# An adaptive-norm mixer and mixture of experts on one core: mixer order, shared pairs, and return scatters that add into two planes

### What does this kernel compute?

```python
h = layernorm(x) * (1 + ca) + sa
x = x + ga * (scan(h @ W_in.T) @ W_out.T + bias)     # state = d*state + (1-d)*seg
h = layernorm(x) * (1 + cb) + sb                     # flat: T = 2048 tokens
scores = sqrt(softplus(h @ router_w.T))
_, idx = top_k(scores + expert_bias, 4)
topv = scores[idx] / sum(scores[idx])
out = sum over the 4 picked experts e of topv[e] * swiglu_e(h)
out = out + swiglu_shared(h)
return x + gb * out
```

### Which lines change?

The return scatters now add to what lies in DRAM. Two planes of one row a token are zeroed early in the kernel; tiles go to the planes by turns, and each scatter waits for the last but one, which went to the same plane. A row's destination is the token alone, so one column replaces 32 in each sent row (289 words for 320). All eight shared batches come before the routed pairs. Six groups of fills, not five, come before the wait for the last send. The last stage adds two rows a token in place of four: VectorE for four batches, TensorE, by identity matmuls, for the other four, and GpSimd for none. In the mixer, the projection, ScalarE's first scaling, the first norm's statistics and the second gate's rows change places in the order, and the first batch's choice of experts moves from the end of its step into the next.

```diff
-    ROW = D + 2 * E
+    ROW = D + E + 1
+    PLANES = 2
-    LATE = 2
-    FIRST_FILLS = 5
-    EARLY = B - LATE
+    FIRST_FILLS = 6
+    EARLY = B
-    POOL_SUMS = (1, 3, 5)
+    PE_SUMS = (1, 3, 5, 7)
...
-    y_dram = nc.dram_tensor("expert_out_dram", (T * K, D), fp32, kind="Internal").ap()
-    y_t = y_dram.rearrange("(t p k) d -> p t (k d)", p=P, k=K)
+    y_dram = nc.dram_tensor("expert_out_dram", (T * PLANES, D), fp32, kind="Internal").ap()
+    y_t = y_dram.rearrange("(t p n) d -> p t (n d)", p=P, n=PLANES)
...
-            g = scored_at(s - 1)
-            return None if g == 0 else g
+            return scored_at(s - 1)
...
-            sp.wait_ge(zeroed, 1)
+            sp.wait_ge(zeroed, 2)
             sp.dma_start(zero_dram, packed[:, 0, :]).then_inc(zero_stored, 16)
+            sp.dma_start(y_dram.rearrange("(p m) d -> p m d", p=P),
+                         rows[:, NT - 1:NT, 0:D].to_broadcast([P, NT * PLANES, D])).then_inc(y_zeroed, 16)
             sp.wait_ge(zero_stored, 16)
...
                 for g in range(G):
                     t = G * r + g
+                    if t < PLANES:
+                        pool.wait_ge(y_zeroed, 16)
+                    else:
+                        pool.wait_ge(y_sent[(t - PLANES) % YR], 16 * ((t - PLANES) // YR + 1))
                     pool.indirect_dma_start(y_dram, bass.IndirectOffsetOnAxis(ap=goes[:, t % YR:t % YR + 1], axis=0),
-                                            yo[:, t % YR, :], None, bounds_check=T * K - 1, oob_is_err=False)\
+                                            yo[:, t % YR, :], None, bounds_check=T * PLANES - 1, oob_is_err=False,
+                                            compute_op=ALU.add)\
                         .then_inc(y_sent[t % YR], 16)
-            for b in POOL_SUMS:
-                q = slice(TPB * b, TPB * (b + 1))
-                pool.wait_ge(y_ld[b], 16)
...
+                if batch(s + 1):
+                    act.wait_ge(xhT_ps, s + 2)
...
-                if s == 3:
+                if s == 5:
                     gate_rows()
                 if chosen_at(s) is not None:
                     choose(chosen_at(s))
...
-                if scored_at(s) == 0:
-                    choose(0)
...
-                then(dve.tensor_tensor(chosen[:, :, :, :], rows_meta[:, u:u + G, :, :],
...
+                dve.tensor_tensor(goes[:, v:v + G], rows_dest[:, u:u + G], bar[:, t:t + G], ALU.add).then_inc(goes_ok, 1)
+                then(dve.tensor_tensor(chosen[:, :, :], rows_w[:, u:u + G, :], tile_is[:, t:t + G, :], ALU.mult))
+                dve.tensor_reduce(sel[:, u:u + G], chosen[:, :, :], AX.X, ALU.add).then_inc(sel_ok, 1)
...
-                then(dve.tensor_tensor(y_all[:, q, 0:2 * D], y_all[:, q, 0:2 * D], y_all[:, q, 2 * D:4 * D], ALU.add))
-                then(dve.tensor_tensor(sums[:, q, :], y_all[:, q, 0:D], y_all[:, q, D:2 * D], ALU.add))
-                then(dve.tensor_tensor(sums[:, q, :], sums[:, q, :],
-                                        gate_b[:, b:b + 1, :].to_broadcast([P, TPB, D]), ALU.mult))
+                gate = gate_b[:, b:b + 1, :].to_broadcast([P, TPB, D])
+                if b in PE_SUMS:
+                    n = PE_SUMS.index(b)
+                    dve.wait_ge(ysum_ps, n + 1)
+                    then(dve.tensor_tensor(sums[:, q, :], bank[n][:, :].rearrange("p (t d) -> p t d", t=TPB), gate,
+                                           ALU.mult))
+                else:
+                    dve.wait_ge(y_ld[b], 16)
+                    then(dve.tensor_tensor(sums[:, q, :], y_all[:, q, 0:D], y_all[:, q, D:2 * D], ALU.add))
+                    then(dve.tensor_tensor(sums[:, q, :], sums[:, q, :], gate, ALU.mult))
                 dve.tensor_tensor(sums[:, q, :], sums[:, q, :], rows_of(b), ALU.add).then_inc(sum_ok, 1)
...
+            for n, b in enumerate(PE_SUMS):
+                q = slice(TPB * b, TPB * (b + 1))
+                pe.wait_ge(y_ld[b], 16)
...
+                for k in range(PLANES):
+                    ins = pe.matmul(bank[n][:, :].rearrange("p (t d) -> p t d", t=TPB), ident[:, :],
+                                    y_all[:, q, k * D:(k + 1) * D], start=(k == 0), stop=(k == PLANES - 1))
+                ins.then_inc(ysum_ps, 1)
```

More of the change, by code:

```diff
@@ L134, in adaln_block @@
         r0, r1, r2, r3, r4, r5 = (sb(f"r{n}", [P, GT, E], fp32) for n in range(6))
-        score, kept, order_, place = (sb(n, [P, GT, E], fp32) for n in ("score", "kept", "order", "place"))
+        score, kept, place = (sb(n, [P, GT, E], fp32) for n in ("score", "kept", "place"))
         key = sb("key", [P, GT, E + 4], fp32)
@@ L165, in adaln_block @@
         hidT = mix_room[:, 6, :].rearrange("p (u g n) -> p u g n", u=2, g=G)
-        chosen = sb("chosen", [P, G, 2, E], fp32)
-        sel = sb("sel", [P, XR, 2], fp32)
+        chosen = sb("chosen", [P, G, E], fp32)
+        sel = sb("sel", [P, XR], fp32)
         goes = sb("goes", [P, YR], i32)
         y_sh = h2T[:, :, :, :].rearrange("p t c n -> p t (c n)")
-        rows_dest = rows[:, :, D:D + E]
-        rows_w = rows[:, :, D + E:ROW]
-        rows_meta = rows[:, :, D:ROW].rearrange("p t (v e) -> p t v e", v=2)
+        rows_w = rows[:, :, D:D + E]
+        rows_dest = rows[:, :, D + E]
         free = w32[:, 0:E, :, :].rearrange("p e h d -> p (e h d)")
-        y_all = free[:, 0:NT * K * D].rearrange("p (t n) -> p t n", t=NT)
-        sums = free[:, NT * K * D:NT * (K + 1) * D].rearrange("p (t n) -> p t n", t=NT)
+        y_all = free[:, 0:NT * PLANES * D].rearrange("p (t n) -> p t n", t=NT)
+        sums = free[:, NT * PLANES * D:NT * (PLANES + 1) * D].rearrange("p (t n) -> p t n", t=NT)
         bank = [ctx.enter_context(nc.psum_tensor(f"bank{n}", [P, 512], fp32)) for n in range(8)]
@@ L203, in adaln_block @@
                              "slots_ok", "meta_ok"))
-        sent, ends_ok, zeroed, zero_stored = (sem(n) for n in ("sent", "ends_ok", "zeroed", "zero_stored"))
+        sent, ends_ok, zeroed, zero_stored, y_zeroed, dest_ok = (
+            sem(n) for n in ("sent", "ends_ok", "zeroed", "zero_stored", "y_zeroed", "dest_ok"))
         filled = [sem(f"filled{h}") for h in range(E // FILLS)]
@@ L212, in adaln_block @@
         y_ld = [sem(f"y_ld{n}") for n in range(B)]
-        pool_step, base_ok, sum_ok, pool_ok = (sem(n) for n in ("pool_step", "base_ok", "sum_ok", "pool_ok"))
+        base_ok, ysum_ps, sum_ok = (sem(n) for n in ("base_ok", "ysum_ps", "sum_ok"))
         out_stored = sem("out_stored")
@@ L248, in shared_batch @@
         def shared_batch(j):
-            if j < EARLY:
-                return j
-            return j - RP if j >= EARLY + RP else None
+            return j if j < EARLY else None
         def routed(j):
-            return j - EARLY if EARLY <= j < EARLY + RP else None
+            return j - EARLY if j >= EARLY else None
         @block.sync
@@ L279, in _ @@
                   .then_inc(ld_experts, 16)
-                if b == 3:
+                if b == 5:
                     sp.wait_ge(gate_ok, 1)
@@ L283, in _ @@
                       .then_inc(gate_stored, 16)
-                if b == 5:
+                if b == 6:
                     sp.wait_ge(gate_stored, 16)
@@ L330, in _ @@
             for b in range(B):
[L331 to L334, removed]
+                sp.wait_ge(sum_ok, b + 1)
                 sp.dma_start(out_t[:, TPB * b:TPB * (b + 1), :], sums[:, TPB * b:TPB * (b + 1), :])\
@@ L352, in _ @@
             pool.iota(part_i[:, :], pattern=[[0, 1]], base=0, channel_multiplier=1).then_inc(consts, 1)
-            for a, b in GROUPS:
-                pool.iota(dest_i[:, TPB * a:TPB * b], pattern=[[K * P + K, TPB * (b - a)]], base=K * P * TPB * a + K,
-                          channel_multiplier=K).then_inc(consts, 1)
+            pool.iota(dest_i[:, :], pattern=[[PLANES * P, NT]], base=0, channel_multiplier=PLANES).then_inc(consts, 1)
             pool.iota(first_i[:, :], pattern=[[SPAN, E]], base=0, channel_multiplier=0).then_inc(consts, 1)
@@ L359, in _ @@
             pool.memset(packed[:, 0, :], 0).then_inc(zeroed, 1)
+            pool.memset(packed[:, NT - 1, 0:D], 0).then_inc(zeroed, 1)
             pool.dma_start(rt_T[:, :, :], router_t).then_inc(ld_router, 16)
@@ L364, in _ @@
             for g, (a, b) in enumerate(GROUPS):
+                if g == 0:
+                    pool.wait_ge(dest_ok, 1)
                 pool.wait_ge(meta_ok, g + 1)
@@ L378, in _ @@
                     t = G * r + g
+                    if t < PLANES:
+                        pool.wait_ge(y_zeroed, 16)
+                    else:
+                        pool.wait_ge(y_sent[(t - PLANES) % YR], 16 * ((t - PLANES) // YR + 1))
                     pool.indirect_dma_start(y_dram, bass.IndirectOffsetOnAxis(ap=goes[:, t % YR:t % YR + 1], axis=0),
-                                            yo[:, t % YR, :], None, bounds_check=T * K - 1, oob_is_err=False)\
```

(96 more changed lines are left out.)

### What does the profiler show before the change?

One profiled execution on the slowest core, in us unless ns is written; L12 is line 12 of the kernel. 1 busy time (PEld: TensorE's weight loads), 2 busy tenths in 40 slices (PEclk: granted clock), 3 DMA queues, 4 the chain that ended last, 5 costly groups with the idle time before them and its releaser, 6 DMA issues.

```text
span 356.0 us, 5648 instructions
## 1 busy us (share of the span) xinstructions
PE 260.2 (73%) x1388; PEld 224.5 (63%) x1388; DVE 214.9 (60%) x653; ACT 166.5 (47%) x436; POOL 188.0 (53%) x199
## 2 busy tenths in 40 slices
PE   1979496777546753899999999999999999800000
PEld 1867385666434543688888888888888888700000
DVE  3365749888767530368856555655565555319996
ACT  3257367887650121346465655565556555500000
POOL 5000352777777750017676665556556666718970
PEclk9998769999856895999999999999999999965555
DMA  7705445799997956775555455555455410069921
GB/s 249 247 0 224 161 164 195 261 315 327 414 317 232 314 215 188 217 204 166 158 168 165 157 178 163 163 166 182 148 175 160 146 53 3 1 219 413 398 89 60
DMA packets 31471, 69.18 MB, mean 194 GB/s; under 512 B 6426, under 2 KB 22972, under 8 KB 29776
## 3 DMA queue, kind: packets, MB, share of 16 engines
q1 hardware_dynamic: 23200, 48.29, 41.4%
q0 software_dynamic: 7808, 18.95, 14.5%
q10 hardware_dynamic: 432, 1.58, 1.1%
HBM read 47.64 MB, written 30.58 MB: 220 GB/s over the span
## 4 chain that ended last, share of the span: by engine, by line
PE 54%; DVE 17%; issue 8%; POOL 7%; DMA 5%; ACT 5%; SPq 3%; ACTq 0%; POOLq 0%; DVEq 0%
PE bank L1031 22%; PE bank L1056 11%; POOL sent_dram L370 6%; PE bank L1007 6%; PE bank L942 4%; PE bank L1042 3%; DVE w L847 3%; PE bank L960 2%; PE bank L881 2%; SPq L296 2%; DVE w L851 2%; ACT mix_room L508 2%; DMA wmod_s<-in_wmod_a_dram 2%; DVE w L849 2%; DVE w L848 2%
## 5 line engine op out<-in xcount | busy, mean ns | idle before, releaser
L379 POOL DMA_INDIRECT expert_out_dram<-mix_room,goes x96 | 97.7, 1018 | 84.2 <-ACT mix_room L541 60.7
L370 POOL DMA_INDIRECT sent_dram<-packed,slot_of x64 | 62.4, 976 | 62.5 <-DVE slot_of L703 36.0
L1031 PE MATMUL bank<-w,wmod_s 128*128 x384 | 91.3, 381 | 1.2 <-issue 0.9
L1031 PEld LDWEIGHTS bank<-w,wmod_s 128*128 128x128 f32 x384 | 69.2, 190 | 9.6 <-issue 2.1
L527 ACT ACTIVATE mix_room<-bank 128x256 f32<-128x256 f32 x56 | 21.5, 384 | 80.3 <-PE bank L1042 80.3
L800 DVE TENSOR_TENSOR mix_room<-mix_room,wa_T 128x256 f32<-128x256 f32 x56 | 24.8, 442 | 55.9 <-ACT mix_room L523 55.9
L1056 PE MATMUL bank<-w,mix_room 128*128 (+1 forms) x224 | 57.7, 380 | 0.9 <-ACT mix_room L527 0.9
L795 DVE TENSOR_SCALAR wa_T<-bank 128x512 f32<-128x512 f32 x56 | 38.6, 689 | 29.1 <-PE bank L1031 29.1
L1056 PEld LDWEIGHTS bank<-w,mix_room 128*128 128x128 f32 x224 | 42.5, 190 | 7.2 <-ACT mix_room L527 1.4
L541 ACT ACTIVATE mix_room<-bank,sel 128x256 f32<-128x256 f32 x96 | 40.2, 477 | 0.0
L1007 PE MATMUL bank<-ident,packed 128*128 128x128 f32 x192 | 29.5, 276 | 9.5 <-DMA packed<-sent_dram 9.5
(11 more groups left out here) (164 smaller groups left out, 362.3 us busy)
## 6 DMA issues: line engine op xcount, KB each, us to landing
packed<-sent_dram SPq DMA_DIRECT2D x96, 160.0 KB, 2.3
w<-in_experts_t_dram SPq DMA_DIRECT2D x8, 1536.0 KB
w<-expert_out_dram SPq DMA_DIRECT2D x8, 1024.0 KB, 12.0
sent_dram<-zero_rows_dram SPq DMA_DIRECT2D x32, 160.0 KB, 2.8
xs<-in_x_dram SPq DMA_DIRECT2D x4, 512.0 KB, 11.0
out_dram<-w SPq DMA_DIRECT2D x8, 256.0 KB, 2.1
expert_out_dram<-mix_room,goes POOLq DMA_INDIRECT x96, 2.4
sent_dram<-packed,slot_of POOLq DMA_INDIRECT x64
```

The costliest lines, as they stand in the source:

```text
L370: pool.indirect_dma_start(sent_dram, bass.IndirectOffsetOnAxis(ap=slot_of[:, t, k:k + 1], axis=0), packed[:, t, :], None).then_inc(sent, 16)
L379: pool.indirect_dma_start(y_dram, bass.IndirectOffsetOnAxis(ap=goes[:, t % YR:t % YR + 1], axis=0), yo[:, t % YR, :], None, bounds_check=T ...
L1031: ins = pe.matmul(bank[2 + j % 2][:, g * D:(g + 1) * D], x_T[:, c, :], w[:, c, :], start=(c == 0), stop=(c == C - 1))
```

### How long did it take before?

| | before |
|---|---|
| median of 3 runs | 356.03 us |
| profiled execution: its own time, its span | 357.8 us, 356.0 us |
| busy: PE, DVE, POOL, ACT | 260.2, 214.9, 188.0, 166.5 us |
| PE busy in 100 to 135, 135 to 150 us | 20.54, 9.97 us |
| PE busy in 200 to 250 us | 50.00 us |
| PE and DVE busy in 330 to 356 us | 0.00, 22.94 us |
| chain that ended last, by engine | PE 54%, DVE 17%, issue 8%, POOL 7%, DMA 5%, ACT 5% |

### Did it help?

The kernel now needs 11.6% more time.

The changed kernel took 397.60 us (median of 4 runs, 396.75 to 397.95), and the kernel before 356.44 us (median of 4). The ratio is 1.1156, with a 95% interval of 1.1121 to 1.1192: 12% slower.

What follows compares the result with a forecast made beforehand. Three stages were taken to set the end: sends and fills, TensorE's routed pairs, and a last stage without TensorE. Last stage, middle and first stage summed as 356 - 21 + 3 - 3 = 335 us, between 326 and 357 us.

Steps and rivals of the forecast that it cites:

- The last stage: After the last scatter's landing: 42 us before, estimated 21 us from first load, 20 VectorE operations and store, so 21 us saved.
- the price of the adding scatter with its hop: Middle stage: up to about 3.2 us before it paces; assumed 3.0 to 3.4 us, costing nothing to 10 us, likeliest 3.
- its worst case: Adding scatter with hop takes 3.9 us: 33 us more in the middle against 24 saved, about 365 us; slower had chance 0.15.
- VectorE's operations: Last stage: 20 operations of 0.7 us, 14 us in all, 12 for its own four batches and 8 for TensorE's.
- The first stage: Sends and fills to about 148 us: the sixth early group of fills takes stores from between row loads, 3 us saved.
- the middle's 3 us: TensorE's routed pairs, to about 312 us: likeliest extra cost of the adding scatters, with TensorE full and its work unchanged.

### Why was the prediction wrong?

**Main cause.** The return scatters became the pace of the middle stage. The results are added into two planes in DRAM, by turns, so each scatter waits for the last but one. An adding scatter lands 3.8 us after its start, and the next but one starts some 0.75 us after that, so a pair of tiles takes 4.61 us where TensorE needs 3.2 us; over 48 pairs the scatters' starts stretched from 153.0 to 218.9 us. With scatters that write (which leaves part of the experts' sum out), into four planes so that none waits for the last but one, the kernel took 331.9 us, and with both parts of the change in place 397.6 us: these two parts together cost 65.7 us, and everything else in the change gains about 26 us against the kernel before, run beside it (358.1 us).

**The step that failed** is the price of the adding scatter with its hop, the time from a landing to the start of the scatter that waited for it. The prediction said that both together may take about 3.2 us before they pace the stage, assumed 3.0 to 3.4 us, and charged 3 us in all, 10 at most; its worst case was 3.9 us and a time of 365 us. They took some 4.6 us. The mechanism was right and the term mis-sized: with 4.6 us its own sum has 48 x 1.4 = 67 us in the middle and comes to 399 us.

Three things were under it. The adding costs GpSimd 1.56 us a scatter, not 0.98, and the rows move only after that: a full tile's first packet starts 2.13 us after the scatter's start, not 1.56. The rest of the landing grew too, from 1.4 us (2.4 less 0.98) to 2.2 us (3.8 less 1.56). The packet records show where: the adding scatter sends a full tile's rows as 128 packets of 1 KB, the writing one as 32 packets of 4 KB, and from the first packet's start to the last one's end this took 1.30 us against 0.50 us (one scatter of each form, with no other DMA traffic: the changed kernel at 341.2 us, the kernel with writing scatters into four planes at 282.2 us). Why the packets differ is not shown. And above the 2.4 us of a writing scatter the prediction left 0.6 to 1.0 us for the addition and the hop together, where the hop alone is 0.75 us. In the trace of before no scatter waited for another's landing, but scatters did wait for ScalarE's results, and there the same time could be read (chain of waits, 295 to 356 us):

```profile
297.77 0.74 ACT mix_room L541 x2
...
298.56 0.71 issue
```

ScalarE is done at 298.5 us and the scatter that it released starts at 299.27 us. With 2.4 us for the landing that makes 3.1 to 3.2 us for a writing scatter, against the 3.2 us that TensorE needs, so nothing was left for the addition.

**Neither part is harmless alone.** With two planes but writing scatters the kernel took 352.6 us at 3.64 us a pair: on the chain 2.8 us landing and 0.71 us hop already exceed TensorE's 3.2 us. With adding scatters but four planes it took 361.2 us: GpSimd then issued without a pause at 1.86 us a scatter, 3.72 us a pair, a floor that the prediction did not look at. Over 331.9 us that is some 21 us for the wait and 29 us for the adding; together they cost some 66 us, 16 more than the sum. With adding scatters the wait costs 36 us, not 21; that is as it should be if each of the longer landings is waited out in full, but no run separates it further.

**How a scatter stalls TensorE.** The scatters' destinations stand in a ring of eight slots, which VectorE refills. In the changed kernel VectorE waited 104 us for old scatters before it refilled a slot, and its clamps, on which TensorE depends, stood behind that. With a ring of 16 destinations that wait went and ScalarE waited 105.5 us for a free result tile instead; the kernel took 398.8 us. With four planes the longer ring changed nothing either (361.1 against 361.2 us). The rings carried the pace and did not set it.

**The last stage was right.** Predicted was 21 us from the last landing to the end; it took 22.9 us (42.1 before). VectorE's operations took 0.61 to 0.70 us on the chain, as assumed; what was left out is that the second batch's sum comes by way of TensorE's 3.43 us.

**The first stage was better than forecast.** Predicted were 3 us; the first return scatter came 7.5 us earlier. The last send started at 120.1 us rather than 129.9 us, mostly since GpSimd's wait for rows from ScalarE shrank from 8.8 to 0.3 us, though that send took 6.18 us to land where it had taken 2.55 us. Which of the reordered steps did it was not tried.

**Where luck came in.** Without the middle's 3 us the prediction's sum is 332 us, and the kernel with writing scatters into four planes took 331.9 us. That they meet so closely is luck: against the trace of before its last stage is 18.5 us shorter, not 21, its first scatter 6.4 us earlier, not 3, and its middle 1.4 us shorter, not the same.

**The rule on adds.** Whether the wait could go was not tried. The Trainium skill, "DMA: Bandwidth & Descriptors", section "Rules for kernel authors", says that an accumulating DMA reads its destination and writes it later, that another write landing in between is lost, and that one should wait for the earlier DMA's semaphore. By that rule the wait cannot simply be dropped. No run here shows a lost sum, since every run kept such a wait for its plane.

### What carries over to other kernels?

A scatter that waits for an earlier one turns its full latency into a rate: count GpSimd's time, the rest of the landing and the hop, divide by how many may be in flight, and compare that with what the fastest engine needs per tile before giving up independent destinations. Where no row shows a wait for a landing, a wait of the same engine for another one may still show the hop. Adding in the DMA halves what is read back at the end, but it is paid for in every tile; here a last stage 19 us shorter cost 66 us in the middle. When the traffic returns at the pace of one queue, a deeper ring only changes which engine waits.

### What did the runs show of the hardware?

The adding form of the scatter took GpSimd 1.56 us where the writing form took 0.98 us (medians), in every run of either form, and its queue held 9,216 more packets (17,024 against 7,808), 96 for each of 96 scatters, with the bytes unchanged (17.95 MB, and 17.94 with the writing form in the changed kernel). With about 0.30 us between two issues that bounds adding scatters of 128 rows to one in 1.86 us and writing ones to one in 1.28 us. The landing of the adding form did not depend on whether two or up to four were allowed in flight (3.8 and 3.9 us), nor on the loads of sorted rows: in the changed kernel the last packet of those ended at 328.4 us, and the scatters started at 339.1 and 341.2 us still landed after 3.8 us. A writing one without those loads (four planes, started at 282.2 us) landed after 2.4 us.

The last 14 of the 96 scatters, in the kernels with either form, are of tiles that hold no rows. The table by stretch of the changed kernel shows it: in 350 to 370 us GpSimd works on 11 scatters, and the DMAs move 1 GB/s.

```profile
350.00:370.00 20.00, 6.65 (x24) 4.17 (x23) 3.59 (x13) 4.70 (x12) 16.87 (x11) 0.68 0.04 1
```

Such a scatter still took GpSimd 1.56 us and landed after 2.7 us (0.98 and 2.1 us in the writing form), so most of its price does not hang on the rows that it moves. In the changed kernel the last rows had landed by 346.7 us, 26 us before the last landing; leaving out the empty tiles was not tried.
